# Recommender tower (26 table look-ups, pair products, three dense layers): another form of the one-hot comparisons, a later load of W_top1, and layer 2 between the halves of a gram

## The chip, the core and the metric

The kernel runs on one core of one Trainium2 chip. The metric is the device time of one launch in microseconds (us). The time before is 131.1 us, the median of 3 runs (128.49 to 136.2).

## What is computed

A batch of 512 samples brings 26 ids each. Each id picks a row of 128 numbers from its own table (1000 to 125,000 rows), and the bottom output is a 27th row. All pairs of the 27 rows are multiplied (351 numbers), the bottom output is put behind them, and three dense layers follow.

```python
e = jnp.stack([tbl_0[ids[:, 0]], ..., tbl_25[ids[:, 25]]], axis=1)
all_emb = jnp.concatenate([r_bottom_output[:, None, :], e], axis=1)
gram = jnp.einsum('bfd,bgd->bfg', all_emb, all_emb)
z = gram[:, _TRIU_I, _TRIU_J]
h = jnp.concatenate([z, r_bottom_output], axis=1)
h = jnp.maximum(h @ W_top1 + b_top1, 0.0)
h = jnp.maximum(h @ W_top2 + b_top2, 0.0)
y = h @ W_top3
```

## The kernel before

The batch is worked in four tiles of 128 samples, t = 0 to 3. Every engine has its own program, written out from one list, `WORK`, and the engines wait for each other by semaphores.

**Two ways to look up.** Eight tables of 1000 rows (and the later half of the samples of a ninth, the "late" table) are looked up on TensorE. SyncE loads such a table into `raw_sb` (L270, L271; four buffers) and its 512 ids, repeated over the partitions, into `ids_spread_sb` (L262; three buffers). A table is 8 chunks of 125 rows. For each chunk a one-hot matrix of 125 x 512 is made: seven chunks by VectorE, which compares the ids with the row number (L394), and one, the last, by ScalarE in two dependent instructions (L460 the distance, L463 its one-hot). ScalarE also rounds the table to `table_hi` (L452), VectorE makes the remainder `table_lo` (L402), and TensorE multiplies both parts with the one-hot chunks (L538, then L542) into a PSUM bank. The other tables are gathered: GpSimd issues 70 indirect DMAs (L310), 18 for each tile (17 for the last two), in groups of four at most, and TensorE turns the gathered rows (L520).

**Fills.** Each look-up, each group of gathered rows and each turn of a hidden layer is a "fill" of one of four PSUM banks; a copy brings it to SBUF (`empty_fill`, L340 to `feat`). Ahead of the first gram ScalarE makes all of these copies; behind it ScalarE and VectorE take turns.

**Stages of a tile.** `gram(t)` (L557) makes the pair products in two rounds of 64 samples (each 64 matmuls, two records in the trace for each), from `feat`; VectorE and ScalarE each bring half of a round to `z` in 8 copies (`empty_gram`, L363). `layer1(t)` waits for all of `z`, but its first product, the one with the bottom output (L573), does not; then come 7 products with `W_top1` (L580). Its result passes the ReLU on both engines (L427, L490), is turned (L526), copied (L348), and multiplied with `W_top2` by `layer2(t)` (L602), behind `bias(t)` (L591). VectorE finishes with L442, which also writes the row sum that is the output.

**Order.** In `WORK` the first part has the eight one-hot look-ups, and after each one group of gathered rows: the five groups of tile 0, then two of tile 1. Then TensorE runs gram 0, the three other groups of tile 1, layer 1 of tile 0, the late table, and the turn of tile 0; and then, for each further tile: gram, layer 2 of the tile before, layer 1, the groups of the next tile, the turn. SyncE's own queue is in order: the load of ids n+3 waits for the one-hots of table n, that of table n+4 for `table_lo` of table n, and `W_top1` (2 MB in one DMA, L286) stands behind table 6.

## Time and profile before

| what | us |
|---|---|
| runs: median, lowest, highest | 131.1, 128.49, 136.2 |
| the profiled execution, its own time | 126.8 |
| its span, first to last instruction | 124.7 |
| TensorE busy | 104.4 |
| GpSimd busy | 76.2 |
| VectorE busy | 65.1 |
| ScalarE busy | 58.8 |

All rows below are of the profiled execution, whose span is its own time less 2.1 us. PE is TensorE's matmuls, PEld its weight loads, DVE VectorE, ACT ScalarE, POOL GpSimd, SP SyncE. A busy time of TensorE counts matmuls that overlap in its pipeline as one stretch.

### The profile page before, as it was taken

The page shows a single profiled execution, that of the slowest core. Times are in us where ns is not written, and L with a number is a line of the kernel's source. Part 1 is how long each engine was busy: PE and PEld are TensorE (multiplying, and loading weights), DVE is VectorE, ACT ScalarE, POOL GpSimd, SP SyncE. Part 2 cuts the span into 40 slices and gives each one's busy share as a digit, 9 for nine tenths or more (in the row PEclk, how much of TensorE's full clock was granted, in tenths as well). Part 3 has the DMA queues.
Part 4 walks back from the last instruction along what each step waited for, and adds up shares of the span by engine and source line. Part 5 has one row for each costly group of instructions (what it writes and reads, how often), then busy time and mean ns, then how long its engine had stood idle before and what let it go on. Part 6 is the DMA issues. An engine that isn't in the chain of part 4 may idle for free.

```text
span 124.7 us, 3330 instructions
## 1 busy us (share of the span) xinstructions
PE 104.4 (84%) x1402; PEld 77.0 (62%) x1402; DVE 65.1 (52%) x163; ACT 58.8 (47%) x123; POOL 76.2 (61%) x78
## 2 busy tenths in 40 slices
PE   5959978969339999656999979998699992999991
PEld 5937755848227788545448755477474582778870
DVE  5099939999209680066952572044670176610131
ACT  4054999999516493566803470052650156600110
POOL 3888888888778877777777777787878600000000
PEclk9999999999995999999999999999999999559999
DMA  3899999999999821212121212121222110000000
GB/s 58 222 298 284 266 260 263 258 340 415 311 248 261 256 56 43 67 45 68 47 63 42 68 42 67 43 63 47 62 49 63 42 26 0 5 5 0 0 0 1
DMA packets 6186, 14.84 MB, mean 119 GB/s; under 512 B 1878, under 2 KB 2519, under 8 KB 6044
## 3 DMA queue, kind: packets, MB, share of 16 engines
q1 hardware_dynamic: 3932, 10.04, 28.9%
q0 software_dynamic: 2240, 4.59, 14.3%
q8 instruction: 11, 0.18, 0.6%
q14 instruction: 3, 0.02, 0.1%
HBM read 14.62 MB, written 0.00 MB: 117 GB/s over the span
## 4 chain that ended last, share of the span: by engine, by line
PE 46%; POOL 34%; issue 13%; DMA 4%; DVE 2%; DVEq 0%
POOL rows_sb L310 34%; PE h_ps L580 17%; PE gram_ps L557 8%; PE h_ps L602 7%; PE fill_ps L520 3%; PE h_ps L573 3%; PE gram_ps L580 2%; PE h_ps L591 2%; DMA rows_sb<-tbl,ids_sb 2%; DMA ids_sb<-ids 1%; DVE feat L340 1%; PE fill_ps L526 1%; PE fill_ps L542 1%; PE fill_ps L538 1%; PE gram_ps L573 0%
## 5 line engine op out<-in xcount | busy, mean ns | idle before, releaser
L310 POOL DMA_INDIRECT rows_sb<-tbl,ids_sb x70 | 75.4, 1076 | 22.4 <-issue 20.7
L394 DVE TENSOR_SCALAR one_hot<-ids_spread_sb,row_number 125x512 fp32r<-125x512 int32 (+1 forms) x63 | 25.8, 476 | 9.7 <-DMA ids_spread_sb<-ids_by_table 8.7
L363 DVE COPY z<-gram_ps 27x112 f32<-27x112 f32 x64 | 16.8, 262 | 15.6 <-PE gram_ps L557 14.8
L340 ACT COPY feat<-fill_ps 128x512 f32<-128x512 f32 (+2 forms) x24 | 19.3, 853 | 8.4 <-PE fill_ps L542 8.1
L580 PE MATMUL h_ps<-w_sb,z 128*128 128x512 f32 (+1 forms) x56 | 21.7, 539 | 0.0
L363 ACT COPY z<-gram_ps 27x112 f32<-27x112 f32 x64 | 15.5, 242 | 13.0 <-PE gram_ps L557 12.4
L538 PE MATMUL fill_ps<-one_hot,table_hi 125*128 125x512 f32 (+1 forms) x72 | 19.9, 417 | 1.2 <-issue 0.7
L557 PE MATMUL gram_ps<-feat 128*27 128x27 f32 x1024 | 13.8, 196 | 7.4 <-issue 5.3
L557 PEld LDWEIGHTS gram_ps<-feat 128*27 128x27 f32 x1024 | 11.6, 107 | 10.0 <-issue 8.8
L542 PE MATMUL fill_ps<-one_hot,table_lo 125*128 125x512 f32 (+1 forms) x72 | 17.6, 388 | 0.0
L580 PEld LDWEIGHTS h_ps<-w_sb,z 128*128 128x128 f32 x56 | 10.6, 190 | 10.4 <-issue 9.6
L538 PEld LDWEIGHTS fill_ps<-one_hot,table_hi 125*128 125x128 f32 x72 | 13.0, 196 | 5.3 <-DVE one_hot L394 1.3
L542 PEld LDWEIGHTS fill_ps<-one_hot,table_lo 125*128 125x128 f32 x72 | 13.6, 196 | 2.9
L520 PE MATMUL fill_ps<-identity,rows_sb 128*128 128x128 f32 x70 | 9.6, 275 | 6.2 <-DMA rows_sb<-tbl,ids_sb 6.2
L490 ACT ACTIVATE h<-h_ps 64x512 f32<-64x512 f32 (+1 forms) x4 | 2.2, 539 | 25.9 <-PE h_ps L580 25.9
L520 PEld LDWEIGHTS fill_ps<-identity,rows_sb 128*128 128x128 f32 x70 | 8.1, 141 | 9.0 <-issue 8.2
L452 ACT CAST table_hi<-raw_sb 125x1024 fp32r<-125x1024 f32 x9 | 9.8, 1085 | 6.3 <-DMA raw_sb<-tbl 6.3
L402 DVE TENSOR_TENSOR table_lo<-raw_sb,table_hi 125x1024 fp32r<-125x1024 f32 x9 | 11.0, 1226 | 2.7 <-ACT table_hi L452 2.7
L427 DVE TENSOR_SCALAR h<-h_ps 64x512 f32<-64x512 f32 (+1 forms) x4 | 2.5, 616 | 18.8 <-PE h_ps L580 18.8
L602 PE MATMUL h_ps<-w_sb,turned_sb 128*128 128x256 f32 x32 | 9.7, 454 | 0.0
L602 PEld LDWEIGHTS h_ps<-w_sb,turned_sb 128*128 128x128 f32 x32 | 6.8, 225 | 2.3 <-issue 1.3
L460 ACT ACTIVATE distance<-ids_spread_sb,minus_row 125x512 bf16<-125x512 int32 (+1 forms) x9 | 6.3, 705 | 2.8 <-DMA ids_spread_sb<-ids_by_table 2.8
(35 smaller groups left out, 54.5 us busy)
## 6 DMA issues: line engine op xcount, KB each, us to landing
raw_sb<-tbl SPq DMA_DIRECT2D x9, 448.0 KB
ids_spread_sb<-ids_by_table SPq DMA_DIRECT2D x9, 256.0 KB, 8.1
w_sb<-w SPq DMA_DIRECT2D x1, 2048.0 KB, 14.3
rows_sb<-tbl,ids_sb POOLq DMA_INDIRECT x70, 3.5
w_sb<-w SPq DMA_DIRECT2D x1, 512.0 KB
raw_sb<-tbl SPq DMA_DIRECT2D x9, 52.0 KB
bottom_sb<-bottom SPq DMA_DIRECT2D x1, 256.0 KB, 5.6
w_spread<-w SPq DMA_DIRECT2D x1, 128.0 KB
```

Source lines behind the costliest of these rows:

```text
L310: pool.indirect_dma_start(rows_sb[:, t % 2, i, :], None, tables[f], bass.IndirectOffsetOnAxis(ap=ids_sb[:, t, f:f + 1], axis=0),).then_inc ...
L340: copy_on(engine)(dst, src).then_inc(emptied[engine], 1)
L363: last = copy_on(engine)(dst, src.rearrange("f s g -> f g s"))
L394: nc.vector.tensor_scalar(like_ids(one_hot_chunk(n, c), n), ids_looked_up(n), row_number[0:SPREAD, c:c + 1], None, ALU.is_equal).then_inc( ...
L402: nc.vector.tensor_tensor(table_lo[0:SPREAD, n % 2], raw("table", n)[0:SPREAD], table_hi[0:SPREAD, n % 2].bitcast(F32), ALU.subtract).then ...
L452: nc.scalar.copy(table_hi[0:SPREAD, n % 2], raw("table", n)[0:SPREAD]).then_inc(table_hi_ready, 1)
L520: last = nc.tensor.transpose(bank[:, at * P:(at + 1) * P], rows_sb[:, t % 2, i], identity[:])
L538: nc.tensor.matmul(into, table_hi[0:SPREAD, m % 2, c], one_hot_chunk(m, c), start=(c == 0), stop=False)
L542: last = nc.tensor.matmul(into, table_lo[0:SPREAD, m % 2, c], one_hot_chunk(m, c), start=False, stop=(c == CHUNKS - 1))
L557: last = nc.tensor.matmul(gram_ps[CLASS * j:CLASS * j + FEATURES, s, 0:FEATURES], e, e, start=True, stop=True)
L580: last = nc.tensor.matmul(bank[:, columns], samples, w1_sb[:, g, columns], start=False, stop=(g == Z_CHUNKS - 1))
L602: last = nc.tensor.matmul(h2_ps, turned_sb[:, t % 2, nb], w2_sb[:, nb], start=False, stop=(nb == HIDDEN1 // P - 1))
```

## The change

VectorE's comparison takes a second operation (add 0.0) and an output for the row sum, `hits`, which nobody reads. ScalarE makes two of the eight chunks, VectorE six. `W_top1` is loaded in eight DMAs, behind table 7 and no longer behind table 6. The two rounds of a gram are separate items of the list: groups 2 and 3 of tile 1 stand between the rounds of gram 0, and the bias and layer 2 of the tile before stand between the rounds of grams 1 to 3. The constant `ones` is set at the start.

```diff
-W1_AFTER_LOAD = 5
-BY_SCALAR = (CHUNKS - 1,)
+BY_SCALAR = (CHUNKS - 2, CHUNKS - 1)
...
-    items += [gram[0]] + g[1][2:] + [layer1[0], late, turn[0]]
-    items += [gram[1], layer2[0], layer1[1]] + g[2] + [turn[1]]
-    items += [gram[2], layer2[1], layer1[2]] + g[3] + [turn[2]]
-    items += [gram[3], layer2[2], layer1[3]]
-    items += [last_turns[0], ("bias", LAST), last_turns[1], layer2[3]]
+    items += [gram[0][0]] + g[1][2:4] + [gram[0][1]] + g[1][4:] + [layer1[0], late, turn[0]]
+    items += [gram[1][0], bias[0], layer2[0], gram[1][1], layer1[1]] + g[2] + [turn[1]]
+    items += [gram[2][0], bias[1], layer2[1], gram[2][1], layer1[2]] + g[3] + [turn[2]]
+    items += [gram[3][0], bias[2], layer2[2], gram[3][1], layer1[3]]
+    items += [last_turns[0], bias[3], last_turns[1], layer2[3]]
...
+        hits = sb("hits", [P, len(LOOKED_UP), CHUNKS])
...
+            def load_w1():
+
+                for g in range(W1_CHUNKS):
+                    sp.dma_start(w1_sb[:, g], w1[:, g]).then_inc(w1_loaded, 16)
...
-                if n + IDS_BUFFERS == W1_AFTER_LOAD:
-                    sp.dma_start(w1_sb[:], w1).then_inc(w1_loaded, 16)
+                if n + RAW_BUFFERS == len(ONE_HOT) - 1:
+                    load_w1()
...
+            nc.vector.memset(ones[:], 1.0).then_inc(ones_ready, 1)
...
                     nc.vector.tensor_scalar(like_ids(one_hot_chunk(n, c), n), ids_looked_up(n),
-                                            row_number[0:SPREAD, c:c + 1], None,
-                                            ALU.is_equal).then_inc(one_hot_by_vector_ready, 1)
+                                            row_number[0:SPREAD, c:c + 1], 0.0, ALU.is_equal, ALU.add,
+                                            accum_out=hits[0:SPREAD, n, c:c + 1]).then_inc(one_hot_by_vector_ready, 1)
...
-                    nc.vector.tensor_scalar(ones[:], identity[0:1], 0.0, 1.0,
-                                                ALU.mult, ALU.add).then_inc(ones_ready, 1)
...
-                    pe.wait_ge(w1_loaded, 16)
+                    pe.wait_ge(w1_loaded, 16 * W1_CHUNKS)
```

`gram(t)` and the copies of it become `gram(t, r)` and `empty_gram(..., t, r)` with unchanged instructions. Line numbers of the changed kernel are shifted by up to 7.

On TensorE, gram 1 and what follows it, before: L526 is the turn of tile 0, L557 gram 1, L591 and L602 bias and layer 2 of tile 0, L573 and L580 layer 1 of tile 1.

```order
L526 MATMUL fill_ps<-identity,h 128x128 x4
L557 MATMUL gram_ps<-feat 27x27 x128
L591 MATMUL h_ps<-b_row,ones 128x256
L602 MATMUL h_ps<-w_sb,turned_sb 128x256 x4
L573 MATMUL h_ps<-w_sb,bottom_turned 128x512
L580 MATMUL h_ps<-w_sb,z 128x512 x7
```

The same place on TensorE in the changed kernel:

```order
L526 MATMUL fill_ps<-identity,h 128x128 x4
L557 MATMUL gram_ps<-feat 27x27 x64
L591 MATMUL h_ps<-b_row,ones 128x256
L602 MATMUL h_ps<-w_sb,turned_sb 128x256 x4
L557 MATMUL gram_ps<-feat 27x27 x64
L573 MATMUL h_ps<-w_sb,bottom_turned 128x512
L580 MATMUL h_ps<-w_sb,z 128x512 x7
```

Bias and layer 2 moved ahead of the gram's second round, so that only L573 stands between that round and L580. Grams 2 and 3 are changed alike.

On ScalarE, the work between two table conversions in the first part, before (L452 the conversion, L460 and L463 the one-hot chunk, L340 the copies of two fills):

```order
L452 CAST table_hi<-raw_sb 125x1024
L460 ACTIVATE distance<-ids_spread_sb,minus_row 125x512
L463 ACTIVATE one_hot<-distance,one 125x512
L340 COPY feat<-fill_ps 128x128x4
L340 COPY feat<-fill_ps 128x512
```

The same place on ScalarE in the changed kernel (L453, L461, L464 and L346 are the same statements):

```order
L453 CAST table_hi<-raw_sb 125x1024
L461 ACTIVATE distance<-ids_spread_sb,minus_row 125x512
L464 ACTIVATE one_hot<-distance,one 125x512
L461 ACTIVATE distance<-ids_spread_sb,minus_row 125x512
L464 ACTIVATE one_hot<-distance,one 125x512
L346 COPY feat<-fill_ps 128x128x4
L346 COPY feat<-fill_ps 128x512
```

A second pair of dependent instructions stands in each table's turn.

On SyncE's queue, from the load of table 6 on, before (L286 is `W_top1`):

```order
L270 DMA raw_sb<-tbl 112x1024
L271 DMA raw_sb<-tbl 13x1024
L286 DMA w_sb<-w 128x4096
L262 DMA ids_spread_sb<-ids_by_table 128x512
L270 DMA raw_sb<-tbl 112x1024
L271 DMA raw_sb<-tbl 13x1024
```

The same place in the changed kernel (L277 is `W_top1`):

```order
L271 DMA raw_sb<-tbl 112x1024
L272 DMA raw_sb<-tbl 13x1024
L263 DMA ids_spread_sb<-ids_by_table 128x512
L271 DMA raw_sb<-tbl 112x1024
L272 DMA raw_sb<-tbl 13x1024
L277 DMA w_sb<-w 128x512 x8
L263 DMA ids_spread_sb<-ids_by_table 128x512
```

`W_top1` moved past the ids of table 6 and the load of table 7; the ids of table 7 still stand behind it.

## Rows read from the trace of the kernel before

**Rows 1.** The page: the chain that ended last, by engine.
```profile
PE 46%; POOL 34%; issue 13%; DMA 4%; DVE 2%; DVEq 0%
```

**Rows 2.** The chain in order of time: start us, us, what.
```profile
54.49 0.94 POOL rows_sb L310
...
55.74 2.94 DMA rows_sb<-tbl,ids_sb
```

**Rows 3.** TensorE in order of time: start, us, instructions, idle before and releaser.
```profile
36.44 0.63 PE L520 MATMUL fill_ps<-identity,rows_sb 128*128 128x128 f32 x4 [4.03 <-DMA rows_sb<-tbl,ids_sb]
...
48.37 1.98 PE L542 MATMUL fill_ps<-one_hot,table_lo 125*128 125x512 f32 x8
...
51.70 2.51 PE L557 MATMUL gram_ps<-feat 128*27 128x27 f32 x161 [0.91 <-ACT feat L340]
```

**Rows 4.** GpSimd in order of time, during VectorE's comparisons and beside VectorE's late table.
```profile
28.09 1.68 POOL L310 DMA_INDIRECT rows_sb<-tbl,ids_sb  x1 [0.30 <-issue]
...
60.74 0.95 POOL L310 DMA_INDIRECT rows_sb<-tbl,ids_sb  x1 [0.30 <-issue]
```

**Rows 5.** VectorE in order of time: comparisons, z copies, and a row sum's read-out.
```profile
26.79 2.86 DVE L394 TENSOR_SCALAR one_hot<-ids_spread_sb,row_number 125x512 fp32r<-125x512 int32 x7
...
59.41 1.40 DVE L394 TENSOR_SCALAR one_hot<-ids_spread_sb,row_number 125x256 fp32r<-125x256 int32 x4
...
73.11 2.19 DVE L363 COPY z<-gram_ps 27x112 f32<-27x112 f32 x8 [0.53 <-PE gram_ps L557]
...
75.97 0.09 DVE L442 DVE_READ_ACCUMULATOR h<-h_ps,w_spread 128x1 f32 x1
```

**Rows 6.** ScalarE in order of time, with its waits in the first part.
```profile
32.45 1.17 ACT L340 COPY feat<-fill_ps 128x512 f32<-128x512 f32 x1 [1.36 <-PE fill_ps L542]
...
37.26 0.72 ACT L460 ACTIVATE distance<-ids_spread_sb,minus_row 125x512 bf16<-125x512 int32 x1 [2.79 <-DMA ids_spread_sb<-ids_by_table]
...
42.38 1.27 ACT L340 COPY feat<-fill_ps 128x512 f32<-128x512 f32 x1 [3.00 <-PE fill_ps L542]
...
...
45.13 0.72 ACT L463 ACTIVATE one_hot<-distance,one 125x512 fp32r<-125x512 bf16 x1
```

**Rows 7.** The DMA issues: KB each, median us to landing.
```profile
w_sb<-w SPq DMA_DIRECT2D x1, 2048.0 KB, 14.3
```

**Rows 8.** TensorE in order of time, gram 2 to the end of gram 3.
```profile
85.03 2.89 PE L557 MATMUL gram_ps<-feat 128*27 128x27 f32 x185 [0.22 <-DVE feat L340]
88.89 1.05 PE L557 MATMUL gram_ps<-feat 128*27 128x27 f32 x71 [0.96 <-issue]
89.86 0.69 PE L591 MATMUL h_ps<-b_row,ones 1*128 1x256 f32 x2
90.49 1.99 PE L602 MATMUL h_ps<-w_sb,turned_sb 128*128 128x256 f32 x8
92.32 1.02 PE L573 MATMUL h_ps<-w_sb,bottom_turned 128*128 128x512 f32 x2
93.17 6.17 PE L580 MATMUL h_ps<-w_sb,z 128*128 128x512 f32 x14
99.18 2.08 PE L520 MATMUL fill_ps<-identity,rows_sb 128*128 128x128 f32 x17
101.09 0.61 PE L526 MATMUL fill_ps<-identity,h 128*128 128x128 f32 x4
101.88 1.38 PE L557 MATMUL gram_ps<-feat 128*27 128x27 f32 x133 [0.17 <-DVE feat L340]
105.53 1.55 PE L557 MATMUL gram_ps<-feat 128*27 128x27 f32 x123 [2.27 <-issue]
```

**Rows 9.** The waits of TensorE: engine, tile and line, releaser, us in total, times, longest.
```profile
PE gram_ps L557 <- issue: 5.3, 4, 2.3
```

**Rows 10.** The chain in order of time, behind gram 3.
```profile
108.22 3.71 PE h_ps L602 x8
```

**Rows 11.** A stretch: us, busy PE, PEld, DVE, ACT, POOL, granted clock, DMA share, GB/s.
```profile
107.00:108.20 1.20, 1.20 (x9) 0.55 (x3) 1.04 (x4) 1.04 (x5) 0.00 (x0) 0.50 0.00 0
```

More of the change, by code:

```diff
@@ L83, in order_of_work @@
     look_ups = [("one_hot", n) for n in range(len(ONE_HOT))]
-    gram, layer1, turn, layer2 = ([(kind, t) for t in range(TILES)] for kind in STAGES)
+    gram = [[("gram", t, r) for r in range(ROUNDS)] for t in range(TILES)]
+    layer1, turn, bias, layer2 = ([(kind, t) for t in range(TILES)] for kind in STAGES)
     last_turns = [("turn", LAST, half) for half in range(2)]
@@ L111 @@
 TURNS = [w for w in WORK if w[0] == "turn"]
-BEFORE_GRAM = sum(w in FILLS for w in WORK[:WORK.index(("gram", 0))])
+BEFORE_GRAM = sum(w in FILLS for w in WORK[:WORK.index(("gram", 0, 0))])
 def emptied_by(n):
@@ L415, in _ @@
                 elif item[0] == "gram":
-                    t = item[1]
-                    if t == 0:
+                    t, r = item[1:]
+                    if t == r == 0:
                         dve.wait_ge(z_preset, 1)
-                    for r in range(ROUNDS):
-                        empty_gram(dve, 0, t, r)
-                    if t == 0:
+                    empty_gram(dve, 0, t, r)
+                    if t == 0 and r == ROUNDS - 1:
                         make_one_hot(LATE)
@@ L478, in _ @@
                 elif item[0] == "gram":
-                    t = item[1]
-                    if t == 0:
+                    t, r = item[1:]
+                    if t == r == 0:
                         act.wait_ge(z_preset, 1)
-                    for r in range(ROUNDS):
-                        empty_gram(act, 1, t, r)
-                    if t == 0:
+                    empty_gram(act, 1, t, r)
+                    if t == 0 and r == ROUNDS - 1:
                         split_table(LATE)
@@ L619, in _ @@
                 elif item[0] == "gram":
[L620 removed]
+                    gram(item[1], item[2])
                 elif item[0] == "layer1":
```

30 lines of the change are left out of this document (14 added, 16 removed).

## The prediction

> **What bounds the kernel now.** I read the chain that ended last first: 34% of it is GpSimd and 46% TensorE [rows 1]. In order of time it is GpSimd alone up to the gather that starts at 54.49 us and the landing of the next one (55.74 + 2.94 = 58.7) [rows 2], and TensorE from there to the end. The reader should not trust the first part. Layer 1 of tile 0 needs that gather, but it also needs the z copies of gram 0, and these ended at 59.4 (VectorE's next instruction starts at 59.41 [rows 5]). So the gathers hold the end by only some tenths, and the second path is the one to look at: the one-hot look-ups, which let gram 0 begin at 51.70 [rows 3]. TensorE in order of time shows what set that date: it stood still for 4.03 us for gathered rows that had not landed, began again at 36.44, and then worked without a gap worth naming until the last look-up's low part (48.37 + 1.98 = 50.35), one ScalarE copy ahead of gram 0 [rows 3]. Behind 59 us TensorE is busy but for idle stretches inside each gram, which no engine released [rows 8].
>
> **The gathers.** While VectorE's comparisons run one behind the other, a gather takes 1.68 us; otherwise 0.95, also beside the late table's comparisons [rows 4], which run at the slower pace the new form should have (below). GpSimd's 35 gathers ahead of the last one of tile 1 would take 0.95 + 0.30 us each: that one starts at 2.8 + 35 x 1.25 = 46.6 and not at 55.74. The Trainium skill, page "SBUF — State Buffer", section "Who interferes with whom", says that VectorE's `tensor_scalar` holds the port pair that it shares with GpSimd when it runs in a two-port mode, and that the form that also writes its accumulator does not enter such a mode; by that rule the 9 us come in full, and rows 4 agree with it as far as 1.68 against 0.95 goes. What it is worth at the end: 58.7 no longer binds, but 59.4 does, so 0 by itself. If the gathers stay slow instead, groups 2 and 3 of tile 1, now between the rounds of gram 0, come up to 1.3 us late.
>
> **The comparisons.** Seven of 512 ids take 2.86 us, 0.41 from one to the next; four of 256, of the late table, take 1.40, 0.33 from one to the next [rows 5]. The new form at full length is not in this trace. Lower bound: the old pace and nothing for the read-out, 0.41. Upper bound: twice the half-length comparison, 0.66, and the read-out at 0.09 [rows 5], 0.75. The nearest row is the half-length comparison; its fixed part counts twice in 0.66, so I take 0.66 with the read-out in it. Six make 4.0 us a table, against 2.9 for seven: VectorE with `table_lo` (about 1.15) goes from 4.0 to 5.1 a table.
>
> **ScalarE's second chunk.** A pair (0.72 and 0.72, and 0.03 behind each, since each waits for the one before) adds 1.5 us to each of 8 tables, 12.0 [rows 6]. Table 0's share falls into a wait for table 1. The other 10.5 meet waits of 1.36, 2.79 and 3.00 us [rows 6], 7.15 together, which come from TensorE's late restart at 36.44 and from ids that landed behind `W_top1`. Those waits should go, so the last scalar chunk ends at 45.85 + 10.5 - 7.15 = 49.2. Adding the same up table by table gives 5.5 us a table for ScalarE, above VectorE's 5.1 and TensorE's some 4.1: ScalarE becomes the bound of the first part. TensorE still has one high chunk (0.25) and the low part (1.98) to do: 51.4; from there to the gram it was 1.35 before (50.35 to 51.70 [rows 3]). Gram 0 starts at about 52.6, 0.9 later. If the waits stay in part, it is up to 3 later; if ScalarE had no more to do than before, it would start some 3 earlier.
>
> **W_top1.** It took 14.3 us to land [rows 7], and the ids of table 6 and the gathers waited beside it; that is the 4.03 us of TensorE. Moved behind table 7 it is issued at about 28 instead of 21.6 and lands at about 42, 16 us before layer 1 needs it: cost 0. What is queued behind it is the ids of table 7, issued at about 32 and landing at about 43. VectorE would need them at 43.2 and ScalarE at 46: cost 0, up to 2 if they land as late as W_top1's neighbours did before. `ones` costs nothing, it is set while VectorE waits for its first ids.
>
> **Gram 0.** Between its rounds stand two fills (0.9 us, earlier work, behind the gram before). The z copies of the second round are later by that, and the 1.24 us idle stretch inside this gram should nearly close (next part): second round done at 52.6 + 3.9 (work) + 0.9 + 0.2 = 57.6. From a round's end to L580 there are 0.1, then 2.19 of copies [rows 5], then some 0.35 for the weight load: 2.65. L580 starts at 60.3 to 60.5 where it started at 59.93: +0.5.
>
> **Grams 1 to 3.** Before, bias, layer 2 and L573 (89.86 to 93.17, 3.3 us [rows 8]) stood between a gram's end and L580 and covered the 2.65. Now only L573 does, 0.85. That opens a wait of 1.8 us per tile; in tile 3 L573 comes in halves, one of which waits as well, so 2.2.
>
> Against it stand the idle stretches that nothing released: 1.24 us in gram 0, 0.83 in gram 1, 0.96 in gram 2, 2.27 in gram 3, 5.3 together [rows 8, 9]. Their places have a pattern. From the one in gram 2 to the one in gram 3 I count 71 + 2 + 8 + 2 + 14 + 17 + 4 + 133 = 251 matmul records [rows 8]; from gram 1's to gram 2's 250. With a weight load each that is some 500 instructions. So I read them as TensorE waiting for its own instructions, where it used up half such a stretch in a gram (15 ns a matmul) faster than the next came, some 3 to 3.6 us after the request. The Trainium skill, page "Runtime: NRT & Kernel Launch", section "Instruction fetch mechanics", has blocks of 256 instructions that are fetched while the one before runs, at a cost "mostly hidden"; the spacing agrees with the blocks, the 2.27 us does not agree with hidden, and taking them as hidden would leave no stretch for the new order to close.
>
> Layer 2 in the middle of a gram slows the use of instructions: 2.5 us in which 10 matmuls run. I put the same 250-record places into the new order: in gram 1 and 2 the critical block now spans layer 2 and takes over 4 us, so 0.83 and 0.96 close. In gram 3 the place falls into layer 2 itself (133 - 128 - 2 = its third record), and the stretch shrinks to about 1.0. Then the clock: behind the 2.27 us the granted clock was 0.50, that is 1.2 GHz [rows 11], and layer 2 took 3.71 us [rows 10] where it took 1.99 at 2.4 GHz [rows 8]. With 1.0 us idle (0.96 in gram 2 left the clock at 2.4 GHz) I expect no fall. From gram start to L580:
> - tile 1: before 7.99; now 1.9 + 0.6 + 1.9 + 1.9 + 2.65 = 9.0: +1.0
> - tile 2: before 8.3 (85.03 to 93.17, and the pipeline's lead); now 9.2: +0.9
> - tile 3: before 11.3; now 3.65 to the block, 1.2, 2.0, 2.65, 0.43 = 9.9: -1.4; with the clock falling again, +0.6.
>
> **Sum.** 0.5 + 1.0 + 0.9 - 1.4 = +1.0, against the profiled execution's own time of 126.8: 127.8 us. The runs of before lie above that execution, the lowest by 1.7, the median by 4.3. Part of this I put to the landings under W_top1, which the change should calm, so I add 3.0, the middle of the two: 130.8, rounded to 131.0. A measurement of this kernel can tell about 2% from no change.
>
> **Rivals.**
> - **The clock falls in the new waits** (slower). Each tile now has 1.8 us of TensorE idle beside a gram, and TensorE waits for ScalarE in the first part. For: the clock fell after 4.03 and 2.27 us idle. Against: not after 0.96 or 1.24. Price: as behind gram 3, 1.8 for a layer 2, 0.5 for a bias, some tenths more, 2.5 us per fall. From one fall on it is 130.3 of its own time, +2.7%; two make 132.8. Measured: 133.5 to 136. Chance 0.27.
> - **The typical run of before loses what the change removes** (faster). The median is 4.3 us above the profiled execution; if all of that hangs on landings beside W_top1 and on idle stretches in grams, the new kernel runs at its own 127.8 nearly every time: 128.0, -2.4%. For: a spread of 6% in three runs. Against: nothing in the profile shows where the other runs lost it. Chance 0.25.
> - **The new form is dearer, or does not free GpSimd.** At 0.75 VectorE needs 5.65 us a table, passes ScalarE and ends 1.2 later; or groups 2 and 3 are 1.3 late. Either gives 132.3. Chance 0.08.
> - **The forecast**: 0.40.
>
> The forecast and most of the third lie within 2%: 0.45. Slower takes the first and the rest: 0.29. Faster 0.26. The likeliest case's own range is 129 to 133. Over all cases the range reaches from 126.5 (gram 0 up to 3 earlier) to 135.5 (two falls of the clock).
>
> **What would show it.** GpSimd's gathers all at 0.95. VectorE's comparisons 0.62 to 0.75 apart with a read-out row each. ScalarE without waits of over 1 us between 20 and 48 us. Gram 0 at 52 to 53. No idle stretch in grams 1 and 2, about 1 us within layer 2 of the third, and 1.8 us of TensorE waiting for the z copies ahead of L580 in tiles 1 and 2. The prediction is wrong if gram 0 starts before 50, if the clock falls behind 60 us, or if the idle stretches stay where they were.

## The result, and the profile after

The changed kernel takes 130.48 us (median of 21 runs, 128.4 to 135.49). The kernel before, in 21 runs, takes 131.71 us (126.64 to 136.91). The ratio is 1.0128, 95% interval 1.0065 to 1.0191: slower, by less than the 2% that a verdict asks for. The ratio compares the runs of each kernel near its lowest, 9 of the changed kernel and only 3 of the kernel before, since the others are longer by what differs from run to run; the medians of all runs go the other way (-0.9%), and the section on why takes that up. The profiled execution of this kernel took 134.25 us. A second one, of the same kernel (e1), took 128.99 us at a mean granted clock of 0.959. It stands nearer to the 126.8 us and 0.959 of the profile before, so the sums are made on it.

TensorE of the changed kernel (e1) in order of time: start, us, instructions, idle before and its releaser.

```profile
49.00 0.96 PE L538 MATMUL fill_ps<-one_hot,table_hi 125*128 125x512 f32 x3 [0.17 <-DVE one_hot L401]
49.80 1.99 PE L542 MATMUL fill_ps<-one_hot,table_lo 125*128 125x512 f32 x8
...
53.14 1.80 PE L557 MATMUL gram_ps<-feat 128*27 128x27 f32 x128 [0.91 <-ACT feat L346]
...
56.94 1.62 PE L557 MATMUL gram_ps<-feat 128*27 128x27 f32 x104 [0.68 <-issue]
...
60.85 6.28 PE L580 MATMUL h_ps<-w_sb,z 128*128 128x512 f32 x14 [1.07 <-DVE z L369]
...
86.84 1.80 PE L557 MATMUL gram_ps<-feat 128*27 128x27 f32 x128 [0.22 <-DVE feat L346]
88.57 0.69 PE L591 MATMUL h_ps<-b_row,ones 1*128 1x256 f32 x2
89.19 1.99 PE L602 MATMUL h_ps<-w_sb,turned_sb 128*128 128x256 f32 x8
91.11 2.05 PE L557 MATMUL gram_ps<-feat 128*27 128x27 f32 x128
93.09 1.12 PE L573 MATMUL h_ps<-w_sb,bottom_turned 128*128 128x512 f32 x2
95.50 6.28 PE L580 MATMUL h_ps<-w_sb,z 128*128 128x512 f32 x14 [1.28 <-DVE z L369]
...
106.14 0.92 PE L602 MATMUL h_ps<-w_sb,turned_sb 128*128 128x256 f32 x3
107.53 1.24 PE L602 MATMUL h_ps<-w_sb,turned_sb 128*128 128x256 f32 x5 [0.48 <-issue]
108.70 1.22 PE L557 MATMUL gram_ps<-feat 128*27 128x27 f32 x123
111.08 0.25 PE L557 MATMUL gram_ps<-feat 128*27 128x27 f32 x5 [1.16 <-issue]
111.26 0.70 PE L573 MATMUL h_ps<-w_sb,bottom_turned 128*128 128x256 f32 x2
113.63 1.22 PE L573 MATMUL gram_ps<-w_sb,bottom_turned 128*128 128x256 f32 x2 [1.67 <-DVE z L369]
114.64 4.28 PE L580 MATMUL h_ps<-w_sb,z 128*128 128x256 f32 x14
118.76 3.19 PE L580 MATMUL gram_ps<-w_sb,z 128*128 128x256 f32 x14
```

Read against [rows 3] and [rows 8]: gram 0 starts 1.4 us later (53.14, 51.70 before). The restart after 4.03 us of waiting for rows is gone, and short waits for one-hots stand ahead of the gram. Grams 1 and 2 run without an idle stretch. From gram 2's start to L580 it is 95.50 - 86.84 = 8.66 us, where it was 93.17 - 85.03 = 8.14: 0.96 us of stretch gone, 1.28 of waiting for z added. This 8.66 is not a fixed number of the kernel: its two other profiles had 7.75 and 7.32 us, with much the same wait for z (1.24), because gram rounds ran faster there. In every profile in which the rounds of a gram stand apart, a round of 128 records took 1.58 to 2.1 us while GpSimd was still issuing gathers, and 1.27 to 1.29 from its last one on (once 1.45, in e3). In e1 the last gather started at 93.59, so both rounds of gram 2 were slow ones. Whether GpSimd, the gathers' traffic or something else beside them slows the rounds was not tried.

In tile 3 the stretch at the third record of layer 2 is there, as small as 0.48, but a second one follows after 123 more records of the gram, 1.16, then 1.67 of waiting for z. Then half of L580 takes 4.28 where the other half takes 3.19: the clock fell (granted 0.73 between 114.6 and 118.8, 1.00 behind it). It fell there in all three profiles of this kernel.

GpSimd and VectorE of the changed kernel (its own profile), in order of time:

```profile
30.15 0.94 POOL L316 DMA_INDIRECT rows_sb<-tbl,ids_sb  x1 [0.30 <-issue]
31.40 1.11 POOL L316 DMA_INDIRECT rows_sb<-tbl,ids_sb  x1 [0.30 <-issue]
```

```profile
43.17 0.74 DVE L401 TENSOR_SCALAR_CACHE_REDUCE one_hot<-ids_spread_sb,row_number 125x512 fp32r<-125x512 int32 x1
43.84 0.08 DVE L401 DVE_READ_ACCUMULATOR one_hot<-ids_spread_sb,row_number 125x1 f32 x1
46.45 0.74 DVE L401 TENSOR_SCALAR_CACHE_REDUCE one_hot<-ids_spread_sb,row_number 125x512 fp32r<-125x512 int32 x1 [2.52 <-DMA ids_spread_sb<-ids_by_table]
47.12 0.08 DVE L401 DVE_READ_ACCUMULATOR one_hot<-ids_spread_sb,row_number 125x1 f32 x1
```

Where [rows 4] had 1.68 us beside comparisons, a gather takes 0.94 now, here and there 1.1 to 1.4. A comparison comes every 0.67 us with its read-out, where [rows 5] gave 0.41. The 2.52 is VectorE waiting for the ids of table 7, which are queued behind `W_top1`. The kernel before had such a wait at another place, for the ids of table 6:

```profile
37.34 1.68 DVE L394 TENSOR_SCALAR one_hot<-ids_spread_sb,row_number 125x512 fp32r<-125x512 int32 x4 [5.36 <-DMA ids_spread_sb<-ids_by_table]
```

SyncE's queue in the profile of the changed kernel:

```profile
29.24 5.49 SPq L277 DMA_DIRECT2D w_sb<-w  x8
34.83 0.38 SPq L263 DMA_DIRECT2D ids_spread_sb<-ids_by_table  x1
```

The ids were asked for at 34.83 (forecast 32), and VectorE could go on at 46.45, 11.6 us later. Most of the lateness is this landing and not the issue. In e3, where the ids stand ahead of `W_top1`, they were asked for at 33.56, so the eight issues (5.49 us here) put them off by 1.3 us; but there they landed within 5.6 us. The three profiles of the changed kernel compare so:

| profile | eight issues, us | ids asked for | us to landing | VectorE's wait | gram 0 starts |
|---|---|---|---|---|---|
| e1 | 4.22 | 33.64 | 9.9 | 0.19 | 53.14 |
| its own | 5.49 | 34.83 | 11.5 | 2.52 | 57.46 |
| e9 | 5.47 | 34.81 | 12.8 | 3.79 | 59.38 |

Two stretches of the changed kernel, its own profile (columns as in [rows 11]), ahead of gram 0 and in the first half of tile 3's L580:

```profile
51.00:53.00 2.00, 1.78 (x4) 1.27 (x5) 0.67 (x3) 0.42 (x1) 1.39 (x3) 0.70 0.14 35
...
119.00:124.00 5.00, 5.00 (x14) 4.05 (x13) 0.00 (x0) 0.00 (x0) 0.00 (x0) 0.55 0.00 0
```

The clock was at half speed, 1.2 GHz, for part of either: behind the 1.30 us that TensorE stood for a late one-hot, and behind the stretches and the z wait of tile 3. The 14 records of L580 took 5.60 us there.

### The profile page after: what moved, and what is told of

The parts are those of the page before. It is cut to its first block, busy times and chain, and to the rows that moved or that the text cites. A ratio compares the mean times of both kernels' runs of the same rounds, so it can differ in the third digit from the quotient of the medians.

```text
span 132.5 us, 3400 instructions
## 1 busy us (share of the span) xinstructions
PE 108.8 (82%) x1402; PEld 75.6 (57%) x1402; DVE 74.9 (57%) x208; ACT 70.6 (53%) x141; POOL 69.5 (52%) x78
## 4 chain that ended last, share of the span: by engine, by line
PE 48%; DVE 21%; DMA 15%; issue 7%; ACT 5%; SPq 2%; DVEq 0%
PE h_ps L580 18%; DVE one_hot L401 11%; PE gram_ps L557 10%; DMA ids_spread_sb<-ids_by_table 9%; DMA raw_sb<-tbl 7%; DVE z L369 6%; PE h_ps L602 6%; PE fill_ps L520 3%; PE fill_ps L542 3%; ACT feat L346 3%; PE gram_ps L580 2%; PE fill_ps L538 2%; DVE table_lo L409 2%; PE h_ps L591 2%; DVE feat L346 1%
## 5 line engine op out<-in xcount | busy, mean ns | idle before, releaser
L316 POOL DMA_INDIRECT rows_sb<-tbl,ids_sb x70 | 68.6, 980 | 22.5 <-issue 20.7
L401 DVE TENSOR_SCALAR_CACHE_REDUCE one_hot<-ids_spread_sb,row_number 125x512 fp32r<-125x512 int32 (+1 forms) x54 | 35.3, 712 | 5.3 <-DMA ids_spread_sb<-ids_by_table 5.3
L538 PE MATMUL fill_ps<-one_hot,table_hi 125*128 125x512 f32 (+1 forms) x72 | 23.4, 430 | 8.0 <-DVE one_hot L401 5.3
L580 PE MATMUL h_ps<-w_sb,z 128*128 128x512 f32 (+1 forms) x56 | 24.4, 596 | 3.9 <-DVE z L369 3.9
L346 ACT COPY feat<-fill_ps 128x512 f32<-128x512 f32 (+2 forms) x24 | 18.7, 850 | 6.2 <-PE fill_ps L542 6.0
L580 PEld LDWEIGHTS h_ps<-w_sb,z 128*128 128x128 f32 x56 | 12.3, 223 | 16.2 <-issue 8.6
L557 PE MATMUL gram_ps<-feat 128*27 128x27 f32 x1024 | 12.7, 193 | 3.6 <-issue 1.6
L557 PEld LDWEIGHTS gram_ps<-feat 128*27 128x27 f32 x1024 | 10.8, 104 | 6.7 <-issue 5.3
L461 ACT ACTIVATE distance<-ids_spread_sb,minus_row 125x512 bf16<-125x512 int32 (+1 forms) x18 | 12.7, 708 | 0.3
L464 ACT ACTIVATE one_hot<-distance,one 125x512 fp32r<-125x512 bf16 (+1 forms) x18 | 12.6, 699 | 0.6
L453 ACT CAST table_hi<-raw_sb 125x1024 fp32r<-125x1024 f32 x9 | 9.9, 1097 | 5.5 <-DMA raw_sb<-tbl 5.5
L602 PE MATMUL h_ps<-w_sb,turned_sb 128*128 128x256 f32 x32 | 8.0, 389 | 0.9 <-issue 0.9
```

The source lines that it names most:

```text
L316: pool.indirect_dma_start(rows_sb[:, t % 2, i, :], None, tables[f], bass.IndirectOffsetOnAxis(ap=ids_sb[:, t, f:f + 1], axis=0),).then_inc ...
L346: copy_on(engine)(dst, src).then_inc(emptied[engine], 1)
L401: nc.vector.tensor_scalar(like_ids(one_hot_chunk(n, c), n), ids_looked_up(n), row_number[0:SPREAD, c:c + 1], 0.0, ALU.is_equal, ALU.add, a ...
L461: nc.scalar.activation(like_ids(away, n), ids_looked_up(n), ACT.Abs, bias=minus_row[0:SPREAD, c:c + 1]).then_inc(distance_ready, 1)
L538: nc.tensor.matmul(into, table_hi[0:SPREAD, m % 2, c], one_hot_chunk(m, c), start=(c == 0), stop=False)
L557: last = nc.tensor.matmul(gram_ps[CLASS * j:CLASS * j + FEATURES, s, 0:FEATURES], e, e, start=True, stop=True)
```

## Experiments

"Before" is the kernel before in the same batch: 131.36 us for e1 to e4, 133.31 for e5 to e8, 132.81 for e9 to e12, 132.06 for e13 to e16, 130.8 for e17 and e18. These batches ran on chip 14, 8, 5, 14 and 14. Times are medians of six runs unless said otherwise. Three medians of the changed kernel alone are 130.48, 131.12 and 131.83 us, so a difference of less than 1.4 us between two such medians shows nothing by itself, and one little above it shows little.

**e1, the changed kernel again**, no edit.

> The changed kernel once more, as the measure for the three runs beside it. Its one profile had the ids of table 7 landing at 46.4 us with VectorE waiting 2.5 us for them, the granted clock low from about 51 us and again behind gram 3, and gram 0 starting at 57.5 us. Theory A (the late ids are built into the order of loads): gram 0 starts at 54.5 to 57.5 again, with VectorE waiting 1.5 us or more for ids. Theory B (the profile was only a disturbed one): gram 0 starts at 52 to 53. In both: idle stretches of less than 0.5 us in grams 1 and 2, and 1.2 to 1.8 us of TensorE waiting for z in tiles 1 and 2.

131.12 us (128.99 to 133.41), before 131.36: medians alike, the lowest 1.8 above before's lowest of that batch (127.23). VectorE waited 0.19 us for the ids and gram 0 started at 53.14, so theory A failed here, and B missed by 0.14 us. With e9 (3.79 us) neither holds: the late ids come in some runs and not in others. Grams 1 and 2 had no stretch, the z waits were 1.50 and 1.28.

**e2, whole grams.** Only the order goes back: each gram whole, layer 2 behind it (grams 2 and 3 alike).

```diff
-    items += [gram[0][0]] + g[1][2:4] + [gram[0][1]] + g[1][4:] + [layer1[0], late, turn[0]]
-    items += [gram[1][0], bias[0], layer2[0], gram[1][1], layer1[1]] + g[2] + [turn[1]]
+    items += gram[0] + g[1][2:] + [layer1[0], late, turn[0]]
+    items += gram[1] + [bias[0], layer2[0], layer1[1]] + g[2] + [turn[1]]
...
```

> The changed kernel with the two rounds of each gram together again and layer 2 behind them. Theory A (two effects that nearly cancel: waits for z of 1.2 to 1.8 us a tile go, idle stretches of 0.8 to 2.3 us in the grams come back, the last with a fall of the clock): within 1.5 us of the changed kernel. Theory B (layer 2 inside the grams is what makes the changed kernel slower; the idle stretches are not tied to the order): 3.5 to 5 us faster than the changed kernel. In the profile A wants idle stretches inside grams at 250 matmul records from each other.

130.5 us (127.67 to 139.26). The idle stretches came back behind 238, 185 and 133 records of grams 1 to 3 (0.81, 1.56 and 2.24 us), the last with layer 2 at half clock (3.78 us), and the z waits went. 130.5 us is 0.6 below e1, inside the noise, and the spans of the two profiles are 127.6 and 127.2. So the split of the grams is a trade whose two sides nearly cancel, as theory A had it. The mean granted clock of the runs was 0.935 here and 0.960 in e1.

**e3, `W_top1` in one DMA, issued behind the ids of table 7** (and layer 1 waits for that one).

```diff
-                for g in range(W1_CHUNKS):
-                    sp.dma_start(w1_sb[:, g], w1[:, g]).then_inc(w1_loaded, 16)
+                sp.dma_start(w1_sb[:], w1).then_inc(w1_loaded, 16)
...
+                if n + IDS_BUFFERS == len(ONE_HOT) - 1:
+                    load_w1()
```

> The changed kernel with W_top1 in one DMA, issued behind the ids of table 7 and ahead of table 8. Theory A (the ids of table 7, issued behind eight DMAs of W_top1 and queued behind their bytes, hold the last look-up): the ids are issued at 33 and land by 42, VectorE waits for no ids behind 10 us, gram 0 starts at 52 to 53, and the time is 1.5 to 3.5 us below the changed kernel's. Theory B (ScalarE's pace alone holds gram 0): no change over 0.7 us.

130.91 us (129.55 to 132.6), 0.2 below e1. No engine waited for these ids any more, but gram 0 started at 53.80, no earlier than in e1, whose own wait had been 0.19. Theory A missed its time and its date of gram 0; B came in. The reading that is left, that the edit takes a loss out of some runs and that this batch had few of them, is argued and not shown.

**e4, the plain comparison** in the changed kernel.

```diff
-                                            row_number[0:SPREAD, c:c + 1], 0.0, ALU.is_equal, ALU.add,
-                                            accum_out=hits[0:SPREAD, n, c:c + 1]).then_inc(one_hot_by_vector_ready, 1)
+                                            row_number[0:SPREAD, c:c + 1], None,
+                                            ALU.is_equal).then_inc(one_hot_by_vector_ready, 1)
```

> The changed kernel with the old form of VectorE's comparison, still six of eight chunks. Theory A (the form frees GpSimd but the gathers hold nothing now): gathers take 1.6 to 2.0 us beside comparisons again, the last gather of tile 1 starts at 50 us or later, groups 2 and 3 of tile 1 arrive up to 1.5 us late between the rounds of gram 0, and the time is within 1 us of the changed kernel's, since ScalarE sets the pace of the tables. Theory B (the slower comparisons are what costs): 1.5 us or more faster than the changed kernel.

128.57 us (126.89 to 130.6), 2.5 below e1, where the theory allowed 1. Gathers took 0.95 to 1.83 us, 1.28 for most beside comparisons, and no instruction of TensorE waited for their rows: six comparisons of 0.41 in a table of 5.45 us leave GpSimd enough time. Gram 0 in the profile started at 53.28, e1's date within 0.2. The mean granted clock rose to 0.975. The lowest times differ alike (126.89 and 128.99). The two profiles do not show where it lies: L580 of tile 3 starts at 114.85 here and at 114.64 in e1. The gain must lie in what happens in some runs only, such as late ids; e13 to e18 show that in part.

**e5, the order of the stages alone**, in the kernel before: both the split of gram 0 and layer 2 inside grams 1 to 3.

```diff
-    items += [gram[0]] + g[1][2:] + [layer1[0], late, turn[0]]
+    items += [gram[0][0]] + g[1][2:4] + [gram[0][1]] + g[1][4:] + [layer1[0], late, turn[0]]
-    items += [gram[1], layer2[0], layer1[1]] + g[2] + [turn[1]]
+    items += [gram[1][0], bias[0], layer2[0], gram[1][1], layer1[1]] + g[2] + [turn[1]]
...
```

> The kernel before with only the order of the stages changed (rounds of gram 0 around groups 2 and 3 of tile 1, bias and layer 2 inside grams 1 to 3). Theory A (z waits of 1.2 to 1.8 us a tile against idle stretches closed, and groups 2 and 3 late since the gathers are still slow): 1 to 3 us slower than before. Theory B (the order is free or better): no slower than before by more than 0.5 us.

132.22 us (131.71 to 136.05), median 1.1 below before, lowest 3.9 above before's lowest (127.86). The expected 1 to 3 us more are neither shown nor refuted by that. TensorE in order of time shows the wait that theory A named:

```profile
52.10 0.66 PE L519 MATMUL fill_ps<-identity,rows_sb 128*128 128x128 f32 x4
56.48 1.09 PE L519 MATMUL fill_ps<-identity,rows_sb 128*128 128x128 f32 x4 [3.72 <-DMA rows_sb<-tbl,ids_sb]
```

With the gathers as late as before, fills put between the rounds of gram 0 wait 3.72 us for their rows. The z waits came as in the changed kernel (1.83, 1.55, 1.67). This order needs gathers that end earlier, by whichever part of the change.

**e6, the new form alone**, in the kernel before: the diff of e4 turned round.

> The kernel before with only the comparison's form changed; VectorE still makes seven of eight chunks. Theory A (0.67 us from one comparison to the next, 7 x 0.67 + 1.15 = 5.8 us a table, VectorE becomes the bound of the first part): gathers at 0.94 us, gram 0 starts at 55 to 56.5, 2.5 to 4.5 us slower than before. Theory B (free gathers pay for it): within 1 us of before.

133.92 us (129.9 to 136.66), 0.6 above before, where 2.5 to 4.5 was expected. A table took 5.8 us, VectorE being the bound with seven comparisons. Gram 0 stood at 57.53 (55 to 56.5 expected), in a profile of 135.61 us. That VectorE becomes the bound of the first part is shown; 0.6 us between such medians is noise, so the price of it is not.

**e7, `W_top1` behind the ids of table 7, alone**, in the kernel before: its one DMA moved as in e3.

> The kernel before with W_top1, still one DMA, issued behind the ids of table 7. Theory A (W_top1's 2 MB held the ids of table 6 and gathered rows, and TensorE with them for 4 us): no wait of TensorE over 1.5 us between 20 and 50, gram 0 starts 2 to 4 us earlier; but the last gathered rows of tile 1 land no earlier than 57 to 58.7 since GpSimd is as slow as before, so layer 1 starts at the same time within 0.5 us and the time is 0 to 1 us below before. Theory B (gram 0 is what counts): 2 to 4 us faster.

132.66 us (128.14 to 134.6), 0.65 below before. The 4.03 us wait of TensorE for rows was gone, but gram 0 started at 51.05 instead of 51.70, where 2 to 4 us earlier was expected. Then a fill waited 1.87 us for rows until 58.91, and layer 1 began at 59.15, the old date (59.07). A gain of the first part alone is taken back by the gathers. The time is as expected, and its 0.65 us is within the noise.

**e8, twelve more warm-up transposes** in the kernel before (one look).

```diff
-WARM_UP = 24
+WARM_UP = 36
```

> The kernel before with 36 warm-up transposes and not 24: twelve more matmul records ahead of everything else, which end before the first look-up could start or little later. Theory A (the idle stretches in the grams are TensorE waiting for instructions, at fixed places of its stream): each stretch comes 12 matmul records earlier, behind record 226 of gram 1 (was 238), 173 of gram 2 (was 185) and 121 of gram 3 (was 133). Theory B (they come from something in the grams or from their timing): the places do not move by 12.

136.5 us. The time says nothing; the places do. TensorE in order of time, grams 2 and 3:

```profile
89.43 2.23 PE L557 MATMUL gram_ps<-feat 128*27 128x27 f32 x173 [0.21 <-DVE feat L340]
93.85 1.27 PE L557 MATMUL gram_ps<-feat 128*27 128x27 f32 x83 [2.19 <-issue]
...
110.03 1.21 PE L557 MATMUL gram_ps<-feat 128*27 128x27 f32 x121 [0.22 <-DVE feat L340]
113.16 1.32 PE L557 MATMUL gram_ps<-feat 128*27 128x27 f32 x128 [1.93 <-issue]
116.99 0.31 PE L557 MATMUL gram_ps<-feat 128*27 128x27 f32 x7 [2.50 <-issue]
```

[Rows 8] had 185 and 133 records ahead of the stretches; here 173 and 121 (in grams 0 and 1, 149 and 226, for 161 and 238). Twelve matmuls more in front move every stretch twelve records forward. They stand at fixed places of TensorE's own instructions, which was the reading. And a second one follows after 128 more records: in dense code every place of this kind can cost, not every second.

The page of the kernel before has a DMA queue that bears on what TensorE waits for (packets, MB, share of 16 engines):

```profile
q8 instruction: 11, 0.18, 0.6%
```

TensorE has 1402 matmul records and as many weight loads here, 2804 in all, which fill just under 11 blocks of 256. In the DMA view, cut into quarters of a us, single packets of this queue move at 52.5, 70.25, 86.5 and 102.75 us, and the stretches of the four grams end 2.2 to 3.0 us behind them, at 55.45, 72.72, 88.89 and 105.53. Other packets of it move where no stretch is. So the trace agrees with instructions that come in blocks. What takes the 2.2 to 3.0 us is open.

**e9, the changed kernel a third time.**

> The changed kernel again, as the measure of the three runs beside it: a lowest time of 128.4 to 129.2 us, and the median 130 to 131.5. In its profile two idle stretches in tile 3, one behind the third record of layer 2 and one behind record 123 of the gram's second round.

131.83 us (129.43 to 134.68), ratio to before 0.990 (0.979 to 1.002): lowest and median a little above what was expected. Both stretches stood where they were expected (0.76 and 1.71 us). VectorE waited 3.79 us for the ids of table 7, gram 0 at 59.38.

**e10, 18 warm-up transposes** in the changed kernel (`WARM_UP = 18`), so that the second place of tile 3 leaves the gram.

> The changed kernel with 18 warm-up transposes and not 24, so that every place at which TensorE waits for instructions comes 6 records later. Theory A (fixed places, 128 records apart when the code is dense): in tile 3 the first moves from the third record of layer 2 to the first record of the gram's second round, the second from record 123 of that round to behind its end, where TensorE waits for z anyway; the 1.16 us stretch goes, the clock falls less often behind it, and the time is 0.8 to 2.5 us below the changed kernel's. Theory B (stretches come from layer 2 inside the gram as such): no change over 0.5 us, and a stretch of about 1.16 us still inside the round.

130.43 us (128.34 to 131.93), 1.4 below e9. That is as expected, but no more than medians of one kernel differ, so the time is not shown by it. The place is. TensorE in order of time, tile 3:

```profile
110.29 1.99 PE L602 MATMUL h_ps<-w_sb,turned_sb 128*128 128x256 f32 x8
112.21 1.27 PE L557 MATMUL gram_ps<-feat 128*27 128x27 f32 x128
115.64 1.01 PE L573 MATMUL h_ps<-w_sb,bottom_turned 128*128 128x256 f32 x2 [2.16 <-issue]
```

No stretch is left inside the second round of gram 3; it stands ahead of L573, where z is waited for anyway. From gram 3's start to L580 it took 8.84 us, where the three profiles of the changed kernel had 10.33, 10.77 and 10.70. The clock still fell behind it (L580 took 3.97).

**e11, half of layer 2 in the gram, half behind it**, to cover the z copies (grams 2 and 3 alike).

```diff
-    items += [gram[1][0], bias[0], layer2[0], gram[1][1], layer1[1]] + g[2] + [turn[1]]
+    items += [gram[1][0], bias[0], first[0], gram[1][1], layer2[0], layer1[1]] + g[2] + [turn[1]]
...
-                    for nb in blocks:
+                    for nb in blocks if half is None else blocks[2 * half:2 * half + 2]:
```

> The changed kernel with only the bias and half of layer 2 (two of four blocks, 1.6 us) inside grams 1 to 3, and the other half behind them. Theory A (what stands behind the gram covers the z copies one for one, and what stands inside it covers the wait for instructions): the z waits of tiles 1 and 2 shrink from 1.2 to 1.5 to 0.2 to 0.6 us; no new stretch over 0.4 us in grams 1 and 2; in tile 3 the second stretch, now behind record 127 of the round with less work ahead of it, grows from 1.16 to about 2.3 us. Together 0.5 to 1.5 us below the changed kernel. Theory B (all or nothing: half a layer 2 lets the stretches in grams 1 and 2 return): no gain.

130.26 us (127.95 to 131.28), 1.6 below e9, hardly more than the noise. The z waits of tiles 1 and 2 fell to 0.59 and 0.38, and in tile 3 the stretches grew (1.31, and 2.54 behind record 127): four matmul records fewer inside, so that code ran denser at the two places, as theory A had it.

**e12, three edits on the changed kernel: the plain form, half of layer 2, 18 transposes.**

> The changed kernel with the old form of the comparison, half of layer 2 inside the grams, and 18 warm-up transposes. Theory A (the three effects add: gathers still land in time with six comparisons a table, z waits shrink by 0.9 us in each of three tiles, tile 3's second stretch falls behind the gram): 2.5 to 5 us below the changed kernel, lowest time 125 to 126.5, and faster than the kernel before by 2% or more in the median. Theory B (they share one cause, or the clock falls decide): within 1.5 us of the changed kernel.

124.61 us (123.82 to 125.21), 7.2 below e9, ratio to before 0.953 (0.946 to 0.959). The expectation was 2.5 to 5, with a lowest time of 125 to 126.5. The granted clock was 0.97 to 1.00 in all six runs, and 0.96 in the mean of e9. Added to the changed kernel one by one, the three edits gave 1.4, 1.6 and 2.5 us, of which only the last is clear of the noise. Taken from this version one by one, they cost 2.2 (e15), 2.8 (e16) and 2.3 us (e13), 7.3 together. That falls of the clock which no longer come are part of it is argued from the granted clocks.

**e13, as e12 but with the sum form.**

> The last version (plain comparison, half of layer 2 inside, 18 warm-up transposes; 124.6 us) with the row-sum form put back. Theory A (the form's price is the wait for the ids of table 7 and a fall of the clock behind that wait, and it is there whatever the order of layer 2): 2.5 to 4.5 us slower than that version, with VectorE waiting 1.5 us or more for ids behind 40 us. Theory B (the three edits work only together, the form has no price of its own): within 1 us of it.

126.91 us (124.95 to 128.71), 2.3 above e12 (which, as for e14 to e16, stood in an earlier batch, on another chip); 2.5 to 4.5 was expected. VectorE stood 2.89 us until 47.47 in a run that issued the ids at 34.67, and gram 0 started at 58.11. TensorE stood 1.31 us for a one-hot there, and behind that the granted clock was 0.50 (52 to 54 us), as theory A had it.

**e14, e12 with `W_top1` behind the ids of table 7** (the diff of e3).

> The same version with W_top1 in one DMA behind the ids of table 7. Theory A (with the plain form the ids already land in time, and ScalarE's pace sets gram 0): within 0.6 us of that version, gram 0 at 53 to 54. Theory B (the late ids cost with either form): 1 us or more faster.

123.94 us (123.45 to 125.41), 8.1 below before's median of 132.06; ratio 0.974 (0.962 to 0.985). It is 0.7 below e12, which is no difference, with gram 0 at 53.60: theory A. The ratio and the 8.1 us differ because before's lowest runs are 5.8 us under its median. TensorE in order of time, tile 2's L580 and gram 3:

```profile
93.92 6.28 PE L580 MATMUL h_ps<-w_sb,z 128*128 128x512 f32 x14 [0.38 <-DVE z L369]
...
106.31 1.23 PE L557 MATMUL gram_ps<-feat 128*27 128x27 f32 x123 [0.45 <-issue]
107.47 1.13 PE L602 MATMUL h_ps<-w_sb,turned_sb 128*128 128x256 f32 x4
109.59 0.59 PE L573 MATMUL h_ps<-w_sb,bottom_turned 128*128 128x256 f32 x2 [1.00 <-issue]
110.02 0.59 PE L573 MATMUL gram_ps<-w_sb,bottom_turned 128*128 128x256 f32 x2
110.45 3.19 PE L580 MATMUL h_ps<-w_sb,z 128*128 128x256 f32 x14
```

L580 of tile 3 starts at 110.45, in e1 at 114.64, and runs at 3.19: the clock held. All six runs lie below all 17 of the kernel before in this batch (126.27 at the least) and below every run of the changed kernel (128.4), so this version is faster than both; by how much over 2% the interval leaves open.

**e15, the same as e12 with 24 transposes.**

> The plain form and half of layer 2 inside the grams, with 24 warm-up transposes. Theory A (TensorE waits for instructions inside the second round of gram 3, behind record 127, and the clock falls behind it): 1.5 to 3 us slower than with 18 transposes, an idle stretch of 2 us or more in tile 3 and a granted clock of 0.5 behind it. Theory B (six transposes change nothing): within 0.6 us.

126.77 us (125.19 to 130.27), 2.2 above e12. A stretch of 1.99 us stood behind record 127 of the second round of gram 3, and from the gram's start to L580 it took 10.05 us instead of 8.32. Expected was 1.5 to 3 with a fall of the clock behind it; the time came in, the fall did not show in the profiled run.

**e16, the same as e12 with the whole of layer 2 inside** (12 runs).

> The plain form and 18 transposes with the whole of layer 2 inside the grams. Theory A (0.6 to 0.9 us more of waiting for z in each of tiles 1 to 3 than with half of it): 1.5 to 2.7 us slower than the version with half. Theory B (the waits do not matter once the clock holds): within 0.6 us.

127.45 us (125.23 to 130.5), 2.8 above e12, just over the 1.5 to 2.7 expected. z waits of 1.55 and 1.54 us, where e12 had 0.68 and 0.38; L580 of tile 1 took 7.97 instead of 6.28, one fall of the clock.

**e17, e14 with the sum form.**

> The best version (plain comparison, half of layer 2 inside, 18 transposes, W_top1 behind the ids of table 7; 123.9 us) with the row-sum form put back. Theory A (the form costs only because VectorE needs 5.2 us from the ids to its last chunk and they land late behind W_top1): with the ids ahead of W_top1 it is within 0.8 us of that version, gram 0 at 53.5 to 54.2. Theory B (the form has a price of its own): 1.5 us or more slower.

125.39 us (124.34 to 126.26), 1.45 above e14. The theory (the form costs only by the late ids) wanted at most 0.8, its rival at least 1.5. No engine waited for ids. Gram 0 started at 54.33 against 53.60 in e14, so 0.7 us lies ahead of it, as VectorE's longer last table would have it. The other 0.7 lies across two batches and stays open.

**e18, e14 with one chunk on ScalarE** (7 runs).

```diff
-BY_SCALAR = (CHUNKS - 2, CHUNKS - 1)
+BY_SCALAR = (CHUNKS - 1,)
```

> The best version with one chunk on ScalarE and seven on VectorE, as in the kernel before. Theory A (the second chunk on ScalarE is what leaves GpSimd room; without it gathers take 1.3 us on average ahead of 32 us and groups 2 and 3 of tile 1 land at 56 or later): gram 0 starts at 50.5 to 51.5, TensorE then waits 3 us or more for gathered rows, and the time is 0.5 to 2.5 us above that version. Theory B (ScalarE's pace is what holds the end): 1 to 2.5 us faster than that version.

125.87 us (123.51 to 127.82), 1.9 above e14 of an earlier batch, as expected; the lowest runs are alike (123.51 and 123.45). TensorE in order of time:

```profile
51.77 1.64 PE L557 MATMUL gram_ps<-feat 128*27 128x27 f32 x128 [0.91 <-ACT feat L346]
53.34 0.66 PE L520 MATMUL fill_ps<-identity,rows_sb 128*128 128x128 f32 x4
57.98 1.09 PE L520 MATMUL fill_ps<-identity,rows_sb 128*128 128x128 f32 x4 [3.98 <-DMA rows_sb<-tbl,ids_sb]
```

Gram 0 starts 1.8 us earlier (51.77; 50.5 to 51.5 expected) and then TensorE stands 3.98 us for rows; the last gather of tile 1 starts at 57.87, in e14 at 51.94. It is the second chunk on ScalarE that gives GpSimd its time here, by way of fewer comparisons in a longer table, and the new form is not needed for it.

## Why the prediction was right and wrong

The forecast was no change (131.0 for a median of 131.1). Measured is 1.3% more by the ratio above. By its own steps:

- **The gathers**: 0.94 at most of them, as said, and 1.1 to 1.4 at the others, so the last one of tile 1 started at 49.99 in e1 and not at 46.6. Their end does not bind, as said. What the form buys here, e18 and e4 show, the second scalar chunk had bought already.
- **The comparisons**: 0.67 us apart, 0.66 said. ScalarE's pace was 5.45 us a table, 5.5 said, and it had no wait of over 1 us between 13 and 49 us.
- **Gram 0**: 53.14 in e1, 52.6 said (the forecast's own terms, 49.2, 0.25, 1.98 and 1.35, add to 52.8). Its idle stretch was to close nearly (0.2) and took 0.68. L580 of tile 0 at 60.85, +0.9 where +0.5 was said.
- **`W_top1` at no cost: missed.** It had the ids of table 7 asked for at 32 and landing at 43, needed at 43.2. They were asked for at 33.6 to 34.8, because the one-hots of table 4, which that issue waits for, came later than said (33.56 in e3, with nothing of `W_top1` ahead), and because the eight issues, which have no price in the forecast, added 0.1 to 1.3 us. They landed 9.9, 11.5 and 12.8 us later, where 11 was said. VectorE waited 0.19, 2.52 and 3.79 us in three profiles of one kernel. The bound of 2 for late landings was too low, and gram 0 came at 57.46 and 59.38 in two of the three; e1, on which the sum below stands, has nearly none of this. With the plain form VectorE waited 0.23 to 1.49 us in four kernels, and it has 1.6 us less to do behind the landing (3.6 us where the sum form takes 5.2).
- **Tiles 1 and 2**: +0.7 and +0.5 (8.58 for 7.90; 8.66 for 8.14) where +1.0 and +0.9 were said. The stretches closed, and the z waits were 1.50 and 1.28 instead of 1.8. The mechanism held; the size for tile 2 is e1's alone, since the two other profiles, with one or both rounds behind the last gather, had 7.75 and 7.32 and so -0.4 and -0.8. The forecast took one pace for all grams.
- **Tile 3: -1.4 said, +0.2 measured.** This is the term of the sum that failed. The stretch at the third record of layer 2 was predicted to the record, about 1.0 long, and was 0.48 (0.93 and 0.76 in the two other profiles). From gram 3's start to L580 it was 10.33 us, 0.85 less than 11.18. But the forecast carried the row of places on at 250 records. The step of 128 that e8 shows was not in it, and so it had nothing for the 1.16 us behind record 123. It also had no fall of the clock there, and named such a fall behind 60 us as a sign of being wrong. Behind the 1.16 us and the z wait of 1.67 the clock did fall, in all three profiles, and from L580's start to the next turn (114.64 to 121.78) it took 7.14 us instead of 6.04. -0.85 + 1.1 is +0.2. e10 shows the second place at work: moved out of the round, the way from gram 3's start to L580 is 1.5 us shorter than in e1. In the time of the whole, six transposes fewer are worth 2.2 us in e12 against e15; the 1.4 us of e10 alone are within the noise.
- **The sum**, on e1, is then 0.9 + 0.7 + 0.5 + 0.2 and three times 0.1 between tiles: 2.6, where the spans differ by 127.2 - 124.7 = 2.5. The forecast had 1.0 of that. By the ratio it is 1.3%, about 1.6 us.
- **The last step: +3.0 for the median**, and the comparison of that with a median of three runs. The 3.0 was near (medians of 130.48 and 131.12 lie 2.1 us above the lowest runs, 128.4 and 128.99), but it was set against 4.3 for the kernel before and so cancelled most of the sum. That 131.0 lies near the measured 130.48 is luck: the step from 126.8 to e1's own time was +2.2 and not +1.0, and the step from there to the median 1.5 and not 3.0. Like against like, the forecast's own +1.0 would have said +0.8%, within the measured interval.
- **The rivals.** "The typical run of before loses what the change removes" was half right: the medians fell by 0.9% while the lowest rose by 1.4%. Before's runs had mean granted clocks of 0.906 to 0.919 by batch, the changed kernel's 0.959 and 0.960 (e9, e1). The lowest time rose and the spread above it fell; the fall of the median, 0.9%, is within the noise. "The clock falls in the new waits" was half right too: it fell in tile 3 again, and ahead of gram 0 where the ids were late, and by the mean granted clocks less often overall.

The rule from the Trainium skill, page "SBUF — State Buffer", section "Who interferes with whom", held for the gathers: beside the accumulating form they took 0.94 us, beside the plain one 1.68. The price is a comparison every 0.67 us instead of every 0.41. What that is worth stood in the order of waits: nothing waited for the gathers once six comparisons filled only 2.5 of a table's 5.45 us. The blocks of 256 instructions of the Trainium skill, page "Runtime: NRT & Kernel Launch", section "Instruction fetch mechanics", agree with e8, with 128 matmul records and a weight load each from one place to the next. Its "mostly hidden" does not hold in these grams: 0.2 to 2.5 us at a place.

## What to carry to other kernels

Compare a forecast made from one profile with that profile's like, not with a median of a few runs, and keep the spread as a result of its own: here the lowest time rose by 1.4% while the median, if anything, fell, and the best version (e14, 123.94 us) came from removing waits and stretches on TensorE, with a granted clock of 0.97 to 1.00 in its runs. Before a faster neighbour is bought with a slower instruction, ask whether anything still waits for the neighbour; and put a small load that is needed soon ahead of a big one (4.7 to 5.6 us to landing instead of 9.1 to 12.8). In dense runs of short matmuls, count the places at which TensorE stands for its own instructions, all of them, and move them to where it waits anyway.

## What the runs showed of the hardware

- The stretches stand at fixed places: 12 matmuls more in front moved all of them by 12 records (e8), and 6 fewer were worth 2.2 us (e12 against e15).
- Longer work between short matmuls shortens them: none in grams 1 and 2 with all of layer 2 inside, and 0.48 to 0.93 us at the place where 2.27 stood; but the next place, 128 records on, then took 1.16 to 1.71.
- A gram round of 128 records took 1.58 to 2.1 us beside GpSimd's gathers and 1.27 to 1.45 from the last one on. What beside the gathers slows it is open.
- The ids of one table (256 KB) landed in 4.7 to 5.6 us ahead of `W_top1` (e3, e14, e17) and in 9.1 to 12.8 behind its eight DMAs (the other profiles with eight).
- One DMA issue of SyncE mostly takes 0.35 to 0.44 us alone; eight of `W_top1` in a row took 4.22, 5.47 and 5.49 us, 0.5 to 0.7 each in the mean. What makes them slower in some runs was not tried.
- In the changed kernel 14 records of L580 on half the columns took 3.19 us at full clock, 4.28, 4.87 and 5.60 where the clock fell.
